# Score products in four quarters of 32 columns of weights, and 96 raw columns of each head in the totals

### Which function is being tuned?

```python
def _L0_attn_b_ref(x, Wq, Wkv_down, Wk_up, Wv_up, Wo):
    ...
    scores = jnp.einsum('bqhd,bkhd->bhqk', q, k) * scale
    attn = jax.nn.softmax(scores, axis=-1)
    out = jnp.einsum('bhqk,bkhd->bqhd', attn, v)
    out = out.reshape(b, t, N_HEADS * HEAD_DIM)
    return out @ Wo.T
...
x = x + _L0_attn_b_ref(_layernorm(x, axis=-1), ...)
```

### What does the change do?

Score products beside and in the steps are made as four products of 32 columns of weights, each into its own 32 partitions of the same bank. The maxima products ahead of the steps (`m < WIDE`) stay whole. `RAW` goes from 64 to 96: GpSimd adds 416 columns of each head, and the totals take 96 raw.

```diff
-        RAW = 64
+        RAW = 96
         GP = BK - RAW
...
+            def by_quarters(bank, rows, columns):
+                for j in range(HPG):
+                    last = mm(ps[j * HD:(j + 1) * HD, bank, :], rows[:, j * HD:(j + 1) * HD], columns, start=True, stop=True)
+                return last
+
             def reduces(m):
...
-                    last = mm(ps[:, bank, :], Qs[0:SK, qb, hd, t * P:(t + 1) * P], Ks[0:SK, hd, j * BK:(j + 1) * BK],
-                              start=True, stop=True)
+                    rows, columns = Qs[0:SK, qb, hd, t * P:(t + 1) * P], Ks[0:SK, hd, j * BK:(j + 1) * BK]
+                    if m < WIDE:
+                        last = mm(ps[:, bank, :], rows, columns, start=True, stop=True)
+                    else:
+                        last = by_quarters(bank, rows, columns)
                 last.then_inc(s_sm, 1)
...
-                mm(ps[:, ring_of_score(e), :], Ks[0:SR, hd, kb * P:(kb + 1) * P], Qs[0:SR, c % NB, hd, :],
-                   start=True, stop=True).then_inc(s_se, 1)
+                by_quarters(ring_of_score(e), Ks[0:SR, hd, kb * P:(kb + 1) * P], Qs[0:SR, c % NB, hd, :]).then_inc(s_se, 1)
```

### Where does the old version spend its time?

How to read it: one execution, slowest core, us unless ns; L and a number is a source line. 1 busy time by engine, 2 the same in 40 slices (tenths; PEclk the granted TensorE clock), 3 DMA queues, 4 the chain that set the end, 5 groups by cost and what they waited for, 6 DMA issues and landing times.

```text
span 587.1 us, 10416 instructions
## 1 busy us (share of the span) xinstructions
PE 541.5 (92%) x3932; PEld 222.0 (38%) x3932; DVE 432.6 (74%) x782; ACT 365.4 (62%) x700; POOL 410.4 (70%) x197
## 2 busy tenths in 40 slices
PE   3878967988999999999999999999999999799987
PEld 3645632343333333333333333333333324223565
DVE  5466648889778788788888877887878772878653
ACT  4455620456667767676676676767767767577343
POOL 4104322692999899999999999999999999620110
PEclk9999986799999999999999999999999999899999
DMA  7000111362000004003000300300130040030011
GB/s 180 2 0 2 35 52 32 81 177 57 1 3 3 2 2 21 2 2 18 5 2 4 19 2 2 19 4 2 7 17 3 1 21 3 2 18 1 2 36 37
DMA packets 20757, 12.87 MB, mean 22 GB/s; under 512 B 9987, under 2 KB 18435, under 8 KB 20707
## 3 DMA queue, kind: packets, MB, share of 16 engines
q1 hardware_dynamic: 17810, 8.53, 11.7%
q0 software_dynamic: 1504, 2.82, 1.8%
q10 hardware_dynamic: 1392, 0.85, 0.6%
HBM read 2.59 MB, written 1.05 MB: 6 GB/s over the span
## 4 chain that ended last, share of the span: by engine, by line
PE 71%; DVE 13%; POOL 9%; ACT 3%; issue 3%; DMA 1%; ACTq 0%; SPq 0%; DVEq 0%; POOLq 0%
PE ps L1094 19%; PE ps L1018 17%; PE ps L1084 16%; DVE mpart L766 7%; PE ps L939 5%; PE ps L1111 4%; PE ps L949 3%; POOL bsum L427 3%; POOL wide L385 2%; PE ps L1115 2%; PE ps L883 1%; PE ps L955 1%; POOL bsum L423 1%; POOL prob L405 1%; ACT prob L467 1%
## 5 line engine op out<-in xcount | busy, mean ns | idle before, releaser
L766 DVE TENSOR_REDUCE mpart<-ps 128x1 f32<-128x512 f32 (+1 forms) x474 | 315.9, 726 | 75.4 <-PE ps L1018 72.8
L543 ACT ACTIVATE prob<-ps 128x512 f32<-128x512 f32 x512 | 266.2, 604 | 77.6 <-PE ps L1084 76.4
L427 POOL TENSOR_TENSOR bsum<-bsum,prob 128x1792 f32<-128x1792 f32 x56 | 223.4, 3989 | 8.0
L1018 PE MATMUL ps<-Ks,Qs 96*128 96x512 f16 x512 | 177.3, 392 | 8.9 <-DVE mpart L766 5.7
L1084 PE MATMUL ps<-Qs,Ks 98*128 98x512 f16 x512 | 169.2, 381 | 1.2 <-DMA Qs<-ml 1.2
L1094 PE MATMUL ps<-prob,V 128*32 128x512 f32 x1024 | 137.2, 608 | 0.0
L423 POOL TENSOR_TENSOR bsum<-prob 128x1792 f32<-128x1792 f32 x28 | 112.0, 3999 | 15.2 <-ACT prob L543 15.2
L1018 PEld LDWEIGHTS ps<-Ks,Qs 96*128 96x128 f16 x512 | 48.7, 98 | 150.2 <-DVE mpart L766 111.9
L385 POOL TENSOR_SCALAR wide<-x,rstd,shift 128x128 f32<-128x128 f32 x40 | 25.2, 642 | 97.4 <-DVE shift L641 97.4
L1084 PEld LDWEIGHTS ps<-Qs,Ks 98*128 98x128 f16 x512 | 48.5, 98 | 51.2 <-ACT prob L543 15.0
L939 PE MATMUL ps<-wide,wh 128*128 128x512 f16 x128 | 38.1, 379 | 4.5 <-DVE wide L656 3.1
(11 more groups left out here) (115 smaller groups left out, 343.4 us busy)
## 6 DMA issues: line engine op xcount, KB each, us to landing
rcol<-osum SPq DMA_DIRECT2D x112, 2.0 KB, 1.8
orec<-orow SPq DMA_DIRECT2D x28, 64.0 KB, 5.9
x<-x_in SPq DMA_DIRECT2D x4, 256.0 KB, 5.8
Ks<-prob SPq DMA_DIRECT2D x32, 32.0 KB, 1.9
out<-x SPq DMA_DIRECT2D x4, 256.0 KB, 2.3
Ks<-prob SPq DMA_DIRECT2D x6, 128.0 KB, 2.7
Ks<-prob POOLq DMA_DIRECT2D x6, 128.0 KB, 3.8
Qs<-prob SPq DMA_DIRECT2D x6, 128.0 KB, 2.8
```

Of the source, the lines that this page charges most:

```text
L427: gp.tensor_tensor(total, total, gp_part(prob[:, s0 + n, :]), ALU.add).then_inc(s_add, 1)
L543: act.activation(prob[:, step % NP, j * BK:(j + 1) * BK], ps[:, ring_of_score(e), :], ACT.Exp, scale=SCALE).then_inc(s_p, 1)
L766: dve.reduce_max(mpart[:, col, j:j + 1], src, axis=AX).then_inc(s_maxed, 1)
L1018: last = mm(ps[:, bank, :], Qs[0:SK, qb, hd, t * P:(t + 1) * P], Ks[0:SK, hd, j * BK:(j + 1) * BK], start=True, stop=True)
```

### How fast was the old version?

| | |
|---|---|
| median of 3 runs | 589.48 us (588.87 to 591.36) |
| profiled execution | 588.95 us |
| its span | 587.1 us |
| TensorE busy | 541.5 us (92%), 3932 products |
| VectorE busy | 432.6 us (74%) |
| ScalarE busy | 365.4 us (62%) |
| GpSimd busy | 410.4 us (70%) |
| chain that ended last | PE 71%, DVE 13%, POOL 9%, ACT 3% |

### What was expected?

The prediction took TensorE to set the pace, with GpSimd close behind. Saving 0.67 us in each of 28 groups of four steps gave 19 us less, so 571 us, with a range of 561 to 583 us.

### What happened to the run time?

The kernel now needs 3.0% less time.

The changed kernel takes 572.00 us (median of 4 runs, 570.66 to 572.86) where the kernel before takes 590.19 us (588.87 to 591.36): a ratio of 0.9695, 95% interval 0.9668 to 0.9722, or 18.2 us less.

A forecast was written before the change was run, and what follows sets the result against it.

The forecast's parts named there:

- The switch costs 0.09 us going into 32 columns and 0.12 us leaving them: On TensorE in each step with maxima, going into 32 columns of weights seemed to cost 0.09 us, leaving them 0.12 us.
- Four f16 quarters last as long as one whole product: In TensorE's score products, four f16 quarters side by side last as one full product; otherwise about 766 us (slower: 0.13).
- The totals: On TensorE, the totals' first part shrinks to 0.71 us; the second grows to 0.66 us for 96 columns.
- GpSimd can follow: GpSimd's adds shrink from 3.99 to about 3.70 us each, 0.87 us less in four steps, so it keeps pace.
- The sum: Four steps with maxima go from 12.56 to 11.89 us, 0.67 us less; over 28 groups, 19 us.
- Nothing from the last sixteen steps: The last sixteen steps, where there are no maxima, were credited with no gain.

### Why was the prediction right?

The main cause: with every product of a step in 32 columns of weights, TensorE no longer switches its width, and a step takes 2.60 us instead of 2.84 us; and GpSimd's smaller adds let the rest of the kernel keep that pace. Either part alone gives little or nothing: with the quarters alone the kernel took 584.9 us (0.7% less), with the 96 raw columns alone 593.8 us (0.8% more), with both 572.0 us (3.1% less).

- **The switch costs 0.09 us going into 32 columns and 0.12 us leaving them.** This was the forecast's reading of two places where the same product followed in the same width and in the other. It held, a little on the low side: with quarters the distances were 0.21 and 0.86 us where they had been 0.31 and 1.00 us, so a step lost 0.24 us and not 0.21 us. That it is the width, and not the change from f16 to f32, was open when the forecast was made. It was shown by a kernel with quarters for the maxima only, in which TensorE goes from 32 to 128 columns and back three times in a step, mostly between f16 products: each round trip cost 0.22 us and the kernel took 640.7 us, where 643 us had been worked out. The Trainium skill states, under "TensorEngine Tiling (Array Packing)", section "Key Properties", that a change of tiling mode drains TensorE. The trace agrees that each change costs time, here 0.09 to 0.14 us. The loads of weights (PEld) show more. First that for a weighing product of the changed kernel, then, in the kernel with quarters for the maxima only, those after a change into 32 columns and out of them ("issue" is time for which the profile shows no wait):

```profile
283.97 0.34 PEld L1102 LDWEIGHTS ps<-prob,V 128*32 128x32 f32 x8
```

```profile
286.95 0.10 PEld L1014 LDWEIGHTS ps<-Ks,Qs 96*32 96x32 f16 x4 [0.23 <-issue]
287.28 0.11 PEld L1093 LDWEIGHTS ps<-Qs,Ks 98*128 98x128 f16 x2 [0.23 <-issue]
```

In one width the weights load 0.21 us ahead of their product (283.97 for 284.18 us), while the product before still streams. Across a change of width they load only when the product itself starts (286.95 for 286.96 us, 287.28 for 287.29 us). Whether the price is the emptying of the engine or the load that comes late, no run here separates.
- **Four f16 quarters last as long as one whole product.** This was the step with the least evidence, as only f32 quarters were to be seen in the trace; if f16 quarters had not streamed side by side, the kernel would have taken about 766 us. They do: sets of four start 0.22 us apart, the same as whole products.
- **The totals.** For the first part 0.71 us was forecast and 0.70 us measured, for the second, with 96 columns, 0.66 us and 0.66 us.
- **GpSimd can follow.** The adds were forecast at 3.70 us by proportion and took 3.74 us. Without this part GpSimd would have taken over: with 448 columns left to it, the quarters' kernel waited for the adds at the totals (1.49 us at one of them), and sixteen steps took 50.4 us, near the 50.7 us of before. With 416 columns they took 48.0 us, and TensorE's totals no longer waited for the adds. It was close: in 47.99 us GpSimd was idle for only 0.74 us, so that its own work came to 47.25 us, and TensorE's, without waits, to 4 x 11.76 = 47.04 us. The two now stand level. The forecast compared only the three adds with TensorE's four steps and left out the division (1.24 us in sixteen steps) and the short pauses between adds; and it didn't work out what the quarters would bring without the smaller adds.
- **The sum, partly by luck.** The forecast was 0.67 us less in each of 28 groups of four steps, 12.56 to 11.89 us, 19 us in all. Two terms of it were off and nearly cancel. Four steps in which TensorE waits for nothing took 11.76 us, 0.80 us less: a step without totals lost 0.24 us and one with totals 0.08 us (4.04 to 3.96 us). That alone would be 3.2 us in sixteen steps. But what sixteen steps take beyond that, TensorE's waits above all, was left out of the forecast, and it rose from about 0.5 us (50.73 less 4 x 12.56) to about 1.0 us (48.03 less 4 x 11.76). So sixteen steps got 2.7 us shorter, the same as the 4 x 0.67 us of the forecast. The largest wait comes once in each chunk, where TensorE transposes the maxima for the next chunk and waits for VectorE: that step took 3.31 us before and 3.34 us after, so the quarters gained nothing in it. A weight load (PEld) of that step, before and after, waits equally long for VectorE's maxima:

```profile
332.53 0.10 PEld L1018 LDWEIGHTS ps<-Ks,Qs 96*128 96x128 f16 x1 [0.50 <-DVE mpart L766]
```

```profile
325.20 0.10 PEld L1014 LDWEIGHTS ps<-Ks,Qs 96*32 96x32 f16 x4 [0.50 <-DVE mpart L766]
```

In the profiled executions the steps with maxima took 18.35 us less and the last sixteen 0.46 us less, but the first exponential of the steps came 2.77 us later, which leaves the 16.0 us between the spans. The medians differ by 18.2 us, with an interval of 16.4 to 19.6 us (the ratio's bounds times 590.19 us).
- **Nothing from the last sixteen steps.** That held nearly: from their first exponential to the end of their last it was 47.92 us before and 47.46 us after, and with the 96 raw columns alone 47.27 us, so the 0.46 us needs no quarters. There are no maxima there, and for long stretches ScalarE goes from one exponential to the next. Fourteen of them took the same time in the kernel before and in the changed one, as these two lines of ScalarE's timeline, before and after, show:

```profile
525.03 6.98 ACT L543 ACTIVATE prob<-ps 128x512 f32<-128x512 f32 x14 [0.76 <-PE ps L1084]
```

```profile
509.22 6.97 ACT L543 ACTIVATE prob<-ps 128x512 f32<-128x512 f32 x14 [0.48 <-PE ps L1014]
```

### What carries over to other kernels?

Look in TensorE's timeline for the same product started once after one of its own width and once after one of another: the difference between the two distances is what keeping one width can save. Here 0.21 us was read so, and the steps without totals lost 0.24 us. When two engines stand within a few per cent of each other, a saving on one shows only if the other is relieved too, even at some cost to the first: here 0.7% less and 0.8% more alone became 3.1% less together. Work out the pace of each engine over a full cycle for every part of a change by itself before adding the parts up, and look for steps in which a third engine holds the pace: here one step in sixteen waited for VectorE and gained nothing.

### What was not expected of the hardware?

VectorE came close to its limit as well. Its timeline in the changed kernel:

```profile
282.89 7.68 DVE L766 TENSOR_REDUCE mpart<-ps 128x1 f32<-128x512 f32 x12 [1.44 <-PE ps L1014]
```

Twelve maxima, those of three steps, run without a gap in 7.68 us, 0.64 us each. Four of them are 2.56 us of a step's 2.60 us, so it is chiefly the steps with totals that still leave VectorE idle time (1.44 us before this stretch).

GpSimd's adds were a little slower beside quarters than beside whole products at the same width: means of 3.742 against 3.719 us at 1664 elements, and 4.012 against 3.989 us at 1792. The runs don't show why.
